# Graph network: the edge list's padding, places for target one-hots, and the length of TensorE's loop while the adjacency matrices are built

**Profile.** The page is one execution under the profiler, slowest core; times in us unless marked ns, Lnnn a source line. Parts: engine busy times, 40 slices in busy tenths (PEclk is TensorE's granted clock), DMA queues, the critical chain, the costliest instruction groups (busy, mean ns, idle before and its releaser), DMA issues. The chain is left out here.

```text
span 3163.9 us, 67043 instructions
## 1 busy us (share of the span) xinstructions
PE 2667.6 (84%) x21276; PEld 2433.0 (77%) x21277; DVE 1710.5 (54%) x3515; ACT 1337.0 (42%) x2639; POOL 1056.4 (33%) x1152
## 2 busy tenths in 40 slices
PE   3888878785799999759888889888888778949999
PEld 2777777775799999738777888788888666739999
DVE  7776767675444444275555555555555543255465
ACT  2444444441233333124554555455555422126666
POOL 2222222220000000127777777777777500000000
PEclk7999999996899999965555555555555578969999
DMA  2333333331000000134444544444444360048072
GB/s 66 99 99 95 99 95 99 94 100 44 1 2 2 2 2 2 47 113 118 120 115 122 121 121 122 117 119 120 117 122 123 73 266 1 1 189 308 26 270 79
DMA packets 224931, 302.91 MB, mean 96 GB/s; under 512 B 104275, under 2 KB 190550, under 8 KB 219318
## 3 DMA queue, kind: packets, MB, share of 16 engines
q1 hardware_dynamic: 185814, 219.65, 22.2%
q0 software_dynamic: 38880, 79.68, 10.1%
HBM read 227.18 MB, written 72.03 MB: 95 GB/s over the span
## 5 line engine op out<-in xcount | busy, mean ns | idle before, releaser
L1087 POOL DMA_INDIRECT layer_R<-source_terms,layer_srcs x810 | 850.3, 1050 | 304.0 <-issue 246.7
L1268 PE MATMUL layer_zp<-layer_Wa,layer_at 64*128 64x192 f32 x1620 | 567.2, 537 | 126.9 <-DVE layer_z L1138 109.6
L532 PE MATMUL build_win<-build_M,build_S 128*128 128x200 bf16 x5312 | 528.3, 257 | 165.8 <-DVE build_M L449 112.4
L532 PEld LDWEIGHTS build_win<-build_M,build_S 128*128 128x128 bf16 x5312 | 456.8, 101 | 232.6 <-DVE build_M L449 115.8
L1268 PEld LDWEIGHTS layer_zp<-layer_Wa,layer_at 64*128 64x128 f32 x1620 | 499.0, 328 | 143.8 <-issue 92.1
L777 PE MATMUL layer_acc<-layer_U,graph_CT 128*128 128x192 f16 x6250 | 518.4, 246 | 20.8 <-DVEq L706 20.8
L777 PEld LDWEIGHTS layer_acc<-layer_U,graph_CT 128*128 128x128 f16 x6250 | 516.6, 98 | 22.5 <-issue 20.9
L1132 DVE TENSOR_TENSOR layer_zp<-layer_zp,layer_R 128x1152 f32<-128x1152 f32 x135 | 184.5, 1367 | 238.8 <-DMA layer_R<-source_terms,layer_srcs 235.7
L598 ACT ACTIVATE build_Cblk<-build_win 128x200 f16<-128x200 f32 x400 | 135.3, 338 | 415.0 <-PE build_win L532 413.9
L1292 PEld LDWEIGHTS layer_acc<-layer_hot,layer_G 128*98 128x98 f32 x1644 | 288.3, 288 | 24.6 <-issue 16.2
L1292 PE MATMUL layer_acc<-layer_hot,layer_G 128*98 128x32 f32 x1644 | 290.9, 347 | 11.1 <-DVE layer_G L1143 9.8
(11 more groups left out here) (254 smaller groups left out, 3012.7 us busy)
## 6 DMA issues: line engine op xcount, KB each, us to landing
layer_ring<-W_blocks SPq DMA_DIRECT2D x41, 1600.0 KB, 8.3
W_blocks<-build_Wwin SPq DMA_DIRECT2D x400, 100.0 KB, 1.8
layer_at<-in_attr SPq DMA_DIRECT2D x135, 192.0 KB, 4.0
C_blocks<-build_Cblk SPq DMA_DIRECT2D x25, 800.0 KB, 3.7
layer_C<-C_blocks SPq DMA_DIRECT2D x25, 800.0 KB, 21.5
layer_rows<-target_rows SPq DMA_DIRECT2D x135, 144.0 KB, 3.4
layer_R<-source_terms,layer_srcs POOLq DMA_INDIRECT x810
layer_Qs<-target_terms SPq DMA_DIRECT2D x135, 36.0 KB
```

Of the source, the lines that this page charges most:

```text
L532: mm = pe.matmul(out, S[:, b, part, 2 * i + u, :, :].rearrange("p a z -> p (a z)"), M[:, i % 2, u, :, :].rearrange("p a z -> p (a z)"), st ...
L1087: nc.gpsimd.indirect_dma_start(R[:, h, u, :], None, P_d, bass.IndirectOffsetOnAxis(ap=srcs[:, s * SE + u:s * SE + u + 1], axis=0)).then_in ...
L1268: mm = pe.matmul(out[u], at[:, h, u * P:(u + 1) * P], Wa[:, :], start=(u % 2 == 0), stop=False, skip_group_check=True)
```

**Starting point.**

| what | value |
|---|---|
| time, median of 3 runs | 3169.61 us (3167.41 to 3179.56) |
| the profiled execution: time, span | 3165.67 us, 3163.9 us |
| granted TensorE clock, mean over the span | 0.758 of full |
| busy over the span: TensorE products, VectorE, ScalarE, GpSimd | 84%, 54%, 42%, 33% |
| building (54 to 745 us): products, VectorE, ScalarE | 555.2 us, 499.6 us, 297.3 us of 691 us |
| granted clock from 54 to 745 us, and from 745 to 763 us | 0.94, 0.68 |

**Reference program.**

```python
def _L0_gnn_ref(x, edge_index):            # 10 steps; all of them use the edge counts C
    w = jax.lax.rsqrt(deg_row[row] * deg_col[col])
    def spmm(feat):
        msg = feat[col] * w[:, None]
        return jax.ops.segment_sum(msg, row, num_segments=n)
    for _ in range(K):
        out = spmm(out) * BETA + h * ALPHA
# reference(): layer 1 gated messages edge by edge, layer 2 two convolutions (C), layer 3 two weighted ones (W)
    h = jnp.maximum(_layernorm(x, axis=-1), 0.0)
    x = x + _L0_gnn_ref(h, edge_index)
    ...
    x = x + _L1_gnn_ref(h, edge_index, edge_attr_64, ...)
    ...
    x = x + _L2_gnn_ref(h, edge_index, ...)
    ...
    x = x + _L3_gnn_ref(h, edge_index, edge_weight, ...)
```

**Patch.** The greatest target of an edge column is limited to node 3124. M has four places, one for each window of a group, and the semaphore's head start is raised to match. The body of TensorE's loop holds four node tiles. To make room, `weight` and `smod` lie in the last tile of `CT`, which is written at the end of the stage.

```diff
@@ edge_ranges, vector
             do(nc.vector.tensor_reduce(most[:, :], rowsI[:, :, :], AX.X, ALU.max))
+            do(nc.vector.tensor_scalar(most[:, :], most[:, :], float(N - 1), None, ALU.min))
@@ build_matrices
-        M = m.sb("M", [P, 2, CH, HALF, 2], BF16)
+        M = m.sb("M", [P, GW, CH, HALF, 2], BF16)
@@ vector, targets
-                        M[:, i % 2, first:end, :, :], colsM[:, :, :].unsqueeze(1).to_broadcast(shape),
+                        M[:, i, first:end, :, :], colsM[:, :, :].unsqueeze(1).to_broadcast(shape),
@@ vector, group
                     if i == 0:
-                        dve.wait_ge(s_built, g * GW + 2)
+                        dve.wait_ge(s_built, g * GW + GW)
                         sources(b * -1 + 1, g + 1)
@@ tensor
-            pe.sem_inc(s_built, 2)
+            pe.sem_inc(s_built, GW)
@@ tensor, products
-                                       M[:, i % 2, u, :, :].rearrange("p a z -> p (a z)"),
+                                       M[:, i, u, :, :].rearrange("p a z -> p (a z)"),
@@ tensor, loop
             node_tile(0, 0, False)
-            with pe.Fori(0, NT // 2) as pair:
-                node_tile(pair * 2 + 1, 1, True)
-                node_tile(pair * 2 + 2, 0, True)
+            with pe.Fori(0, NT // 4) as four:
+                for u in range(4):
+                    node_tile(four * 4 + 1 + u, (1 + u) % 2, True)
             turn(NT - 1, 0)
@@ scalar
-                    act.wait_ge(s_built, j * WPT + u + 3)
+                    act.wait_ge(s_built, j * WPT + u + 1 + GW)
@@ gnn
-            smod = m.sb("smod", [P, ETK], F16)
-            weight = m.sb("weight", [P, ETK], F32)
+            weight = CT[:, NT - 1, 0:2 * ETK].bitcast(F32)
+            smod = CT[:, NT - 1, 2 * ETK:3 * ETK]
```

**Predicted.** The prediction took the building stage, ending at about 764 us, to pass on all time saved: 28 us (jumps) + 33 (padding) + 2 (four places) = 63 us, from 3169.6 to about 3107 us, range 3092 to 3123.

**Effect.** The kernel takes 3080.12 us (median of 8 runs, 3074.11 to 3082.68) against 3170.75 us before. Savings are worked out from the ratio throughout; the two medians here differ by 90.6 us.

What follows compares the result with a forecast made beforehand.

Steps and rivals of the forecast that it cites:

- The padding: Last two groups of the building stage: 45.8 us become 12 to 13 us once they touch nothing, giving 33 us.
- The jumps: TensorE's loop in the building stage: six fewer jumps back at about 4.7 us each, giving 28 us.
- The rival that was written down: TensorE's longer body delays instructions, say 1.66 us at some 40 groups: adds 66 us, ending at 3173 us; no separate chance.
- the four places: VectorE's 131.5 us wait before target one-hots mostly comes back at the next group's source one-hots; given 2 us.

**Why the prediction was wrong.**

The main cause of the measured outcome is a sum of three gains in the building stage, on which everything later waits: some 29 us by the limited padding, 30 us by fewer jumps of TensorE's loop, 25 us by the four places for target one-hots (the forecast had put these at 2), each measured with that part made alone (3138.67, 3139.80 and 3144.42 us, where the kernel before took 3170.22, 3169.56 and 3169.56 us in the same comparisons). All three together took 92 us off.

**The padding was priced right within its uncertainty.** It was forecast that the last two groups, 45.8 us, would become ordinary ones and give 33 us. They take 10.0 us now, and the limit alone gave 29 us (23 to 34). In the trace of that run the two groups took 10.4 us, 35 us less. The forecast had allowed 12 to 13 us for them, because its 5.8 us of products were read at a group of 64 products; these two have 48 each.

**The jumps were priced right in sum, in part by luck.** A jump is the step from the end of TensorE's loop body back to its start. Six fewer at 4.7 us each were to give 28 us; the longer loop body alone gave 30 us (24 to 36). That the pauses of 3.7 to 4.8 us belong to the jump back is shown by that run: TensorE's unexplained waiting in the stage fell from 53.2 to 28.4 us when its 11 jumps became 5. But the price was 3.93 + 1.66 - 0.91 us, read at one jump, and that second pause of 1.66 us stands behind none of the other ten. Their own pause is longer, 4.47 us in the mean, and at each of them the granted clock is 0.5 of full for 3.4 to 6.8 us, from between 2.6 us before the pause ends and 0.5 us after it; at the jump that was read it stayed at full. One of the ten, before the change:

```profile
405.30 3.70 PE L532 MATMUL build_win<-build_M,build_S 128*128 128x200 bf16 x24 [4.45 <-issue]
```

At the jump that was read, 20 such products took 1.89 us, so 24 would take 2.27. The 1.4 us more that these products take at the lower clock happen to be near the 1.66 us of the pause that isn't there.

What TensorE waits for in these pauses, no run shows. There is one at each jump and none that recurs along the longer straight stretch, and at each of the 11 pauses before and the 5 after the change a packet of instructions, 16,384 bytes, starts between 0.2 us before the pause begins and 1.3 us after it. That doesn't make the packet the cause: such packets also come without a pause, and their records don't say whose instructions they bring. Nor can the page's count of these packets (200 before, 189 after) stand as a sign of the jumps, for the run with four places alone has 172 with all 11 jumps, and none on record from 182 to 230 us.

**The rival that was written down didn't happen.** It was that the longer body would make instructions arrive late all along. With the longer body alone TensorE's unexplained waiting over the stage was 28.4 us, 23.3 us of it in the pauses of 5 jumps, and from one `turn` to the next a node tile without a jump took no longer than before, 24.6 us in the mean in both.

**The step that failed was the four places, put at 2 us.** The argument was: behind the first target one-hots of a group stand the source one-hots, which wait for the whole previous group, so "the lead can't grow past that; most of this wait comes back there". The premise holds: VectorE's wait at the source one-hots rose from 12.5 to 62.1 us. But it is about how far the engine may run ahead of TensorE, and that wasn't what cost time. In an ordinary group of before both engines are busy 4.7 of 5.7 us, TensorE waits for VectorE's target one-hots (0.18 and 0.82 us in the group shown), and VectorE's period is its own work plus the idle time behind its sequencer's control work: 5.68 us from 390.434 to 396.116 us, 1.00 us of it idle (0.83 and 0.17 us). The forecast's 2 us left out the sequencer, whose records in the trace are the waits, branches and register loads, and which reached the loop's end at +3.371 us while the engine worked until +4.206 us. With two places the fourth window's target one-hots wait for the second window, and that holds the sequencer 0.47 us in the median group while the engine is still at work on earlier instructions (those of 392.296 and 392.695 us in the group shown). The engine's idle time appears later, at the next group's first instruction, behind the loop's branch and a register load: 0.83 us in one group of before, 0.17 us in one of after. Of the 99 distances from one group to the next, 50 are now below 5.6 us, where none was. With the four places alone, 49 three-column groups with no jump and no `turn` in them went from 5.79 to 5.26 us in the mean, 25.8 us together, near the 25 us measured. The account isn't closed by that: in the same trace the other 19 three-column groups, in which a jump or a `turn` falls, became 13.5 us longer together, and why stays open.

The runs settle which wait it is. With four places and only the fourth window made to wait as before, the kernel took 3169.09 us, nothing gained on 3170.22 us. With four places and only the first window made to wait as before, the one that the profile names as the end of the idle time, it took 3146.37 us, nearly all of the 25 us kept. The sequencer stood 0.47 us at the fourth window in the median group of the first of these two traces, and 0.09 us in the second.

**The sum.** 33 + 28 + 2 should have been about 29 + 30 + 25. The rest of some 8 us to the 92 lies within the parts' uncertainty of 5 to 6 us each.

**What to carry to other kernels.**

In this kernel a semaphore wait took time from VectorE's sequencer while its data path showed no idle time: 0.47 us at the fourth window in the median group of before, 0.09 us after. The idle time, 0.83 us in the group shown, stood at the next group's first target one-hots, behind the loop's branch and a register load. So where an engine's program has loops, branches and register loads, ask of each wait how much control work follows before the next engine instruction. Here the wait to loosen was the one ahead of the long control stretch (with the fourth window held, 3169.09 us, nothing was gained), not the one at which the idle time is seen (with the first window held, 3146.37 us, nearly all of the gain stayed). A releaser in a view of waits is an inference: here it named TensorE's `build_win`, whose last product for that wait had started at 393.78 us, while VectorE's sequencer got to the wait at 395.07 us. Where the named engine was long done, look at what the waiting engine's sequencer did before.

**What the runs showed of the hardware.**

- The 0.47 us for which VectorE's sequencer stood at one semaphore wait came back as idle time of its engine behind the next two engine instructions, which ran without a gap: 0.83 us where it is 0.17 us without the hold. Of the 0.65 us by which the two groups differ, 0.47 are the sequencer's later arrival at the loop's branch and 0.19 a register load that took longer.
- From the loop's branch to the start of the next engine instruction VectorE's sequencer took 1.66 us in the group shown (393.805 to 395.466 us, before the change). The register load from SBUF took 0.47 us of it there, and 0.29 us in the median of all such loads.
- A jump back of TensorE's long loop body cost 5.1 us from one `turn` to the next (29.7 against 24.6 us) before the change and 6.6 us after it (30.2 against 23.6 us): its pause stayed as long (4.4 us in the mean before, 4.7 after), while the groups around it became faster. At 10 of the 11 jumps before and all 5 after, the granted clock was 0.5 of full for 3.4 to 6.8 us, starting between 2.9 us before the pause ends and 0.6 us after it.
- GpSimd's small subtractions in this stage became shorter without being touched, 180.33 to 122.69 us of busy time for the same 300 instructions. The runs tell with what it goes: 118 us with four places alone and 126 with the first window held, 170 and 169 with the fourth held and with the third and the fourth, 179 with the longer loop body and 183 with the limit. So it comes with the loose wait at the fourth window; by what means, no run shows.
